# The attention pattern transposed as 32-bit words of two keys, and V for even and odd keys

**Trace summary.** The page is one execution under the profiler, slowest core; times in us unless marked ns, Lnnn a source line. Parts: engine busy times, 40 slices in busy tenths (PEclk is TensorE's granted clock), DMA queues, the critical chain, the costliest instruction groups (busy, mean ns, idle before and its releaser), DMA issues.

```text
span 605.6 us, 8209 instructions; the slowest of 8 cores (602.9 to 605.6 us)
## 1 busy us (share of the span) xinstructions
PE 458.7 (76%) x2688; PEld 294.9 (49%) x2688; DVE 472.2 (78%) x744; ACT 338.4 (56%) x668; POOL 269.3 (44%) x285
## 2 busy tenths in 40 slices
PE   1259145468523799999668999985979999599996
PEld 1124022134212356666445666653657766367775
DVE  4846997979998889999998699998969873753332
ACT  1048557576652777876536778773557544243431
POOL 1260873955735243546243226572252731515332
PEclk9999999999999989999778999997889999799999
DMA  4610631112200051211000442210024241016420
GB/s 138 122 41 2 197 102 52 54 52 56 87 0 0 3 120 52 52 45 36 14 1 2 105 86 53 46 46 1 0 65 101 41 101 31 0 40 147 91 58 20
DMA packets 24838, 34.24 MB, mean 57 GB/s; under 512 B 5914, under 2 KB 22234, under 8 KB 24666
## 3 DMA queue, kind: packets, MB, share of 16 engines
q1 hardware_dynamic: 23740, 33.46, 23.3%
q10 hardware_dynamic: 1056, 0.26, 0.2%
HBM read 32.42 MB, written 1.28 MB: 56 GB/s over the span
## 4 chain that ended last, share of the span: by engine, by line
PE 50%; DVE 32%; issue 6%; ACT 6%; DMA 2%; POOL 2%; ACTq 0%; DVEq 0%; SPq 0%; POOLq 0%
PE bank L611 23%; PE bank L640 13%; DVE q L1024 3%; DVE q L1190 3%; DVE ee L1171 3%; DVE rsum L1173 2%; DVE pf L1024 2%; PE bank L688 2%; PE bank L686 1%; ACT ee L815 1%; PE bank L671 1%; DVE th L1024 1%; PE bank L555 1%; DVE vt L1023 1%; DVE xq L1024 1%
## 5 line engine op out<-in xcount | busy, mean ns | idle before, releaser
L640 PE MATMUL bank<-w,uring 128*128 128x192 f32 x576 | 114.0, 337 | 0.0
L640 PEld LDWEIGHTS bank<-w,uring 128*128 128x128 f32 x576 | 101.2, 199 | 7.3 <-issue 1.9
L611 PE MATMUL bank<-tT,w1h 128*128 128x384 f16 x384 | 98.6, 340 | 1.5 <-ACT ai L829 1.5
L611 PE MATMUL bank<-tT,w1l 128*128 128x384 f16 x384 | 97.7, 337 | 0.0
L883 POOL TENSOR_TENSOR uring<-uring,lring 128x384 f32<-128x384 f32 x48 | 56.1, 1173 | 79.4 <-DVE uring L1296 47.6
L883 POOL TENSOR_TENSOR uring<-uring,wring 128x384 f32<-128x384 f32 x48 | 51.8, 1081 | 88.3 <-DVE uring L1296 86.3
L937 POOL TENSOR_SCALAR ee<-ee,rs 128x187 f32<-128x187 f32 x96 | 54.9, 590 | 61.6 <-DVE rs L1177 61.6
L1024 DVE TENSOR_SCALAR lring<-lring 128x384 f32<-128x384 f32 x96 | 38.6, 402 | 55.1 <-ACT lring L793 55.1
L793 ACT ACTIVATE lring<-bank,lift 128x384 f32<-128x384 f32 x96 | 55.7, 581 | 34.3 <-PE bank L611 33.3
L719 ACT ACTIVATE uring<-bank 128x384 f32<-128x384 f32 x96 | 46.9, 489 | 49.1 <-PE bank L611 49.0
L1296 DVE SCALAR_TENSOR_TENSOR uring<-uring,lring 128x384 f32<-128x384 f32 x96 | 67.4, 702 | 3.3
(11 more groups left out here) (191 smaller groups left out, 896.1 us busy)
## 6 DMA issues: line engine op xcount, KB each, us to landing
lring<-w_rows SPq DMA_DIRECT2D x96, 96.0 KB, 3.5
wring<-w_rows SPq DMA_DIRECT2D x96, 96.0 KB, 3.5
lring<-in_w SPq DMA_DIRECT2D x4, 768.0 KB, 5.5
uring<-in_w SPq DMA_DIRECT2D x4, 768.0 KB, 4.7
w<-in_w SPq DMA_DIRECT2D x1, 2304.0 KB, 9.3
x<-in_x SPq DMA_DIRECT2D x8, 192.0 KB
ee<-in_wqk SPq DMA_DIRECT2D x1, 960.0 KB, 7.5
out<-res SPq DMA_DIRECT2D x8, 96.0 KB
```

The lines of the kernel that those rows point to most:

```text
L611: last = mm(ps[:, 0:COLS], w[:, col:col + 128], T[:, j, :], start=n == 0, stop=n == 4)
L640: last = mm(o, slot_cols(u[t3 % RING][:, :], s), w2[:, t3, :], start=False, stop=t3 == TILES - 1, skip_group_check=True)
```

**Old kernel.**

| what | value |
|---|---|
| time, median of 2 runs | 609.13 us (608.29 to 609.98) |
| profiled execution: its time, and its span | 607.44 us, 605.6 us |
| busy: TensorE, VectorE, ScalarE, GpSimd | 458.7, 472.2, 338.4, 269.3 us |
| chain that ended last: TensorE, VectorE, issue, ScalarE | 50%, 32%, 6%, 6% |
| ScalarE copy of the pattern L837, 128x576 int16, x48 | 35.4 us, 738 ns each |
| TensorE products of pattern and V L671, x96 | 23.7 us, 282 ns each |

**Task.**

```
h = token_pool(x)                        # 375 rows -> 187 tokens of 192 channels
xq = round/clip to int8 steps of  layernorm(h) @ Wqkv.T + b      # q, k, v: 12 heads of 16
s  = fq(q @ k.T / 4);  p = log_int_softmax(s)                   # p is 0 or a power of two
o  = fq(p @ v);  h = h + fq(o @ Wproj.T + b)
h  = h + moe_ffn(layernorm(h))           # 16 experts, top 4, swiglu
```

**Modification.** The pattern tile gets rows of 188 (187 keys and a zero), and each pair of neighbouring keys is transposed as one 32-bit word: three transposes of 94 words in place of eight of 16-bit elements. ScalarE's copy separates the two halves of each word, so `pt` holds 94 rows with the even keys in columns 0 to 383 and the odd keys in 384 to 767. V is computed for even and for odd keys of each sequence, 94 rows each, from every second column of `xT`; it has no mask, and the factor 2^64 is folded into its scale and bias. The power tile is written to `pat` by the multiply before the mask, and the mask is made in place.

```diff
-        pat = sb("pat", [128, GW + 12], i16)
+        pat = sb("pat", [128, UNITS, PW], i16)          # PW = 188, PAIRS = 94
-        pt = [sb(f"pt{i}", [128, 288], f32) for i in range(2)]
+        pt = [sb(f"pt{i}", [128, COLS], f32) for i in range(2)]
-        pf = sb("pf", [128, 3, C], f32)
-        vf = pf
+        pf4 = sb("pf4", [128, 4, C], f32)
+        pf, vf = pf4[:, 0:3, :], pf4[0:PAIRS, :, :]
...
                 elif name in ("v0", "v1"):
-                    for s in ((0, 1) if name == "v0" else (2,)):
-                        o = B_M[:, 192 * (s % 2):192 * (s % 2) + 192]
+                    k0 = KEY_COL[int(name[1])]
+                    for odd in range(2):
+                        o = B_M[0:PAIRS, 192 * odd:192 * odd + 192]
                         for j in range(3):
-                            last = mm(o, slot_cols(xT[:, j, :], s), wqk[:, j // 2, 768:960], ...)
+                            last = mm(o, xT[:, j, k0 + odd:k0 + odd + PW - 1:2], wqk[:, j // 2, 768:960], ...)
...
-                            mm(o, V[:, b, 4 * g + i, :], P[:, 192 * b:192 * b + 192], start=True, stop=False)
-                            last = mm(o, V[:, 2 + b, 4 * g + i, :], P[:, 384:576],
-                                      start=False, stop=True)
+                            for odd in range(2):
+                                q0 = COLS * odd + 192 * b
+                                last = mm(o, V[0:PAIRS, 2 * b + odd, 4 * g + i, :], P[:, q0:q0 + 192],
+                                          start=odd == 0, stop=odd == 1)
...
-                        for n in range(2):
-                            w0, q0 = (3 * i + n) * UW, 384 + 64 * n
-                            nc.tensor.transpose(ps[:, 256 * n:256 * n + 128], src[:, w0 + main[n]:w0 + main[n] + 128],
-                                                id16[:])
-                            nc.tensor.transpose(ps[64 * n:64 * n + 64, q0:q0 + 128],
-                                                src[:, w0 + rest[n]:w0 + rest[n] + 64], id16[:])
-                        w0 = (3 * i + 2) * UW
-                        nc.tensor.transpose(ps[:, 128:256], src[:, w0 + main[1]:w0 + main[1] + 128], id16[:])
-                        nc.tensor.transpose(ps[:, 128:192], src[0:64, w0 + main[0]:w0 + main[0] + 128],
-                                            id16[0:64, 0:64])
-                        for n in range(2):
-                            rows, q0 = slice(64 * n, 64 * n + 64), 512 - 128 * n
-                            last = nc.tensor.transpose(ps[rows, q0:q0 + 64], src[rows, w0 + rest[n]:w0 + rest[n] + 64],
-                                                       id16[rows, rows])
+                        for s in range(3):
+                            w0 = (3 * i + s) * PAIRS
+                            last = nc.tensor.transpose(slot_cols(B_PT[0:PAIRS, 0:COLS], s), words[:, w0:w0 + PAIRS], id32[:])
...
-                        S.activation(pt[i % 2][:].bitcast(i16), B_PT[:, 0:288].bitcast(i16), ACT.Relu, bias=patlow[:]
-                                     ).then_inc(v_pt.sem, 1)
+                        S.activation(pt[i % 2][0:PAIRS, :].bitcast(i16).rearrange("p (w c) -> p w c", w=2),
+                                     B_PT[0:PAIRS, 0:COLS].bitcast(i16).rearrange("p (c w) -> p w c", w=2), ACT.Relu,
+                                     bias=patlow[0:PAIRS, :]).then_inc(v_pt.sem, 1)
...
-                            return vrow[:, j, :].unsqueeze(1).to_broadcast([128, 3, C])
+                            return vrow[0:PAIRS, j, :].unsqueeze(1).to_broadcast([PAIRS, 4, C])
...
-                ts(vf[:], vf[:], MAGIC, MAGIC, ALU.add, ALU.subtract).then_inc(a_v_dve.sem, 1)
+                ts(vf[:], vf[:], MAGIC * VLIFT, MAGIC * VLIFT, ALU.add, ALU.subtract).then_inc(a_v_dve.sem, 1)
-                ts(vf[:], vf[:], 127.0, -128.0, ALU.min, ALU.max).then_inc(a_v_dve.sem, 1)
-                ts(vt[par][:, 0:2, :, 0:DH], heads[:, 0:2], 2.0**64, None, ALU.mult)
-                for m in range(2):
-                    last = ts(vt[par][:, 2 + m, :, 0:DH], heads[:, 2], vmask[:, m:m + 1], None, ALU.mult)
-                last.then_inc(a_v_dve.sem, 1)
+                ts(vt[par][0:PAIRS, :, :, 0:DH], heads, 127.0 * VLIFT, -128.0 * VLIFT, ALU.min, ALU.max
+                   ).then_inc(a_v_dve.sem, 1)
...
+                ve.wait_ge(*v_pt_ps.at(b, 4 * (g - 1) + 3))
-                V.scalar_tensor_tensor(q1[:].bitcast(bf16), f4.bitcast(bf16), 6.0, ee[:], ALU.subtract, ALU.mult
+                V.scalar_tensor_tensor(pat[:, :, 0:UW].bitcast(bf16), f4.bitcast(bf16), 6.0, ee[:], ALU.subtract, ALU.mult
                                        ).then_inc(sem, 1)
                 ve.wait_ge(*b_back.at(b, f + B_T6))
-                ve.wait_ge(*v_pt_ps.at(b, 4 * (g - 1) + 3))
-                ts(pp[:, 0:GW].bitcast(u16), f4.rearrange("p u n -> p (u n)"), 0x7F80, 0, ALU.bitwise_and,
-                   ALU.bitwise_or).then_inc(sem, 1)
+                flat = pat[:].rearrange("p u n -> p (u n)").bitcast(u16)
+                ts(flat, flat, 0x7F80, 0, ALU.bitwise_and, ALU.bitwise_or).then_inc(sem, 1)
```

More of the change, by code:

```diff
@@ L43 @@
 HALF = (UW + 1) // 2
+PAIRS = (UW + 1) // 2
+PW = 2 * PAIRS
+VLIFT = 2.0**64
 SHARE = 4
@@ L117, in build @@
         lnscale = sb("lnscale", [128, 2], f32)
-        vmask = sb("vmask", [128, 2], f32)
         negh = sb("negh", [128, 4], f32)
@@ L134, in build @@
         hi, lo_rest, lo_main = split[:, :, 0:C], split[:, :, C:256], split[:, :, 256:384]
-        xT = sb("xT", [128, 3, COLS], f16)
+        xT = sb("xT", [128, 3, COLS + 2], f16)
         stats = sb("stats", [128, 3, 8], f32)
@@ L258, in build @@
         a_v_lin = Signal("a_v_lin", 2)
-        a_v_dve = Signal("a_v_dve", 3)
+        a_v_dve = Signal("a_v_dve", 2)
         b_sc_ps = Signal("b_sc_ps", 24)
@@ L457, in _ @@
                            (prow[:, 0, :], a["sp_row"].to_broadcast([128, C])),
-                           (prow[:, 1, :], a["bp_row"].to_broadcast([128, C])),
-                           (vmask[:], a["vmask"])])
+                           (prow[:, 1, :], a["bp_row"].to_broadcast([128, C]))])
             load_chunk(0)
@@ L554, in misc @@
                     for j in range(3):
-                        last = mm(B_M[:, 0:COLS], wqk[:, j // 2, f0:f0 + 128], xT[:, j, :], start=j == 0, stop=j == 2)
+                        last = mm(B_M[:, 0:COLS], wqk[:, j // 2, f0:f0 + 128], xT[:, j, 0:COLS], start=j == 0, stop=j == 2)
                     last.then_inc(a_qk_ps.sem, 1)
                 elif name in ("v0", "v1"):
-                    for s in ((0, 1) if name == "v0" else (2,)):
-                        o = B_M[:, 192 * (s % 2):192 * (s % 2) + 192]
+                    k0 = KEY_COL[int(name[1])]
+                    for odd in range(2):
+                        o = B_M[0:PAIRS, 192 * odd:192 * odd + 192]
                         for j in range(3):
-                            last = mm(o, slot_cols(xT[:, j, :], s), wqk[:, j // 2, 768:960], start=j == 0, stop=j == 2)
+                            last = mm(o, xT[:, j, k0 + odd:k0 + odd + PW - 1:2], wqk[:, j // 2, 768:960],
+                                      start=j == 0, stop=j == 2)
                     last.then_inc(a_v_ps.sem, 1)
@@ L663, in body @@
                         V = vt[bv % 2]
-                        P = pt[i % 2][:].bitcast(bf16)
+                        P = pt[i % 2][0:PAIRS, :].bitcast(bf16)
                         if i == 0:
                             pe.wait_ge(*v_lin.at(bv, g - 1))
-                            pe.wait_ge(*a_v_dve.at(bv, 2))
+                            pe.wait_ge(*a_v_dve.at(bv, 1))
                         pe.wait_ge(*v_pt.at(bv, 4 * g + i))
@@ L674, in body @@
                         last.then_inc(v_av_ps.sem, 1)
                     for bv, g, i in v_steps(k, t):
-                        pp = pat
-                        ps = B_PT[:].bitcast(f16)
-                        src = pp[:].bitcast(f16)
+                        words = pat[:].rearrange("p u n -> p (u n)").bitcast(f32)
                         pe.wait_ge(*b_back.at(bv, NB * g + B_PAT))
                         pe.wait_ge(*v_pt.at(bv, 4 * g + i - 1))
-                        main, rest = (0, REST), (128, -PAD)
@@ L744, in body @@
                             n = 2 - i
-                            S.copy(xT[:, 2 * i:2 * i + n, :].bitcast(f32), B_M[:, 0:192 * n].rearrange(
+                            S.copy(xT[:, 2 * i:2 * i + n, 0:COLS].bitcast(f32), B_M[:, 0:192 * n].rearrange(
                                 "p (s c) -> p s c", s=n)).then_inc(a_xT.sem, 1)
@@ L763, in body @@
                                 if runs(k):
-                                    sc.wait_ge(*a_v_dve.at(k, 2))
+                                    sc.wait_ge(*a_v_dve.at(k, 1))
                             n = 2 - i
-                            S.copy(pf[:, 2 * i:2 * i + n, :], B_M[:, 0:192 * n].rearrange("p (s c) -> p s c", s=n)
```

(21 more changed lines are left out.)

**Forecast.** The prediction took TensorE, running its queue in program order, and VectorE together to bound the kernel. 609.1 us less 8 for the transposes, less 2 for V, plus 1 for the copy gave about 600 us, between 592 and 607.

**Effect.** New time over old: 0.9882, so faster.

| | time, us | against the kernel before |
|---|---|---|
| before | 608.66 | |
| after | 601.38 | ratio 0.9882, 95% interval 0.9868 to 0.9896: 7.3 us less |

Some executions ran slower, with one die behind the other (one of 11 after, 623.34 us): medians in this document count all executions, ratios and intervals the others alone, so the two can differ by some tenths of a microsecond.

The account below looks back on a forecast made before the run.

Parts of the forecast that it names:

- The set: One head's transposes on TensorE: three 32-bit ones take 0.45 us in place of 1.11 us, 0.66 us less per head.
- the sets held about 26 us of the path: Between 230 and 530 us, the whole sets of eight transposes hold about 26 us of the chain.
- only about half of this would reach the end: Of 15 us taken from the path by shorter transposes, about half is given back, leaving 8 us.
- The reason for the half: Where TensorE and VectorE are both full, VectorE has little to spare, and the softmax keeps its length.
- 2.2 us to spare in 60 us: VectorE's idle time in a 60 us window where both engines are full, used for giving back about half.
- The step that failed is the term for V: VectorE's work on V goes from three passes to two, 0.5 us less for each of four blocks, 2 us.
- The 1 us for ScalarE's longer copy: ScalarE's pattern copy grows about 0.15 us per head over 0.74 us; 1 us lost where the next product waits.
- The way to the other side: Copy of every second 16-bit word takes 1.3 us, not 0.74 us; 48 times 0.2 us give 618 us; no own chance.

**Why the prediction was nearly right, and where it missed.**

The main cause: the change makes a head's set of transposes of the softmax pattern 0.75 us shorter on TensorE (1.12 us to 0.37 us), and this makes the kernel 7.3 us faster, 608.66 us to 601.38 us. With everything of the change kept and five idle transposes of alternating tile shape added to each head, so that a set took 1.09 us again, the kernel took 610.5 us (ratio to before 1.0031, interval 1.0018 to 1.0044). With the pattern's part of the change alone (the 32-bit transposes, their layout and the longer copy) it took 599.6 us (ratio 0.9850), with V's part alone 608.7 us (ratio 0.9990).

Forecast were 600.0 us in a range from 592 to 607; measured were 601.4 us. Step by step:

- The set was put at 0.45 us, from 32-bit transposes that load 16 columns of weights. It measured 0.37 us with 94 columns: the load of the next weights runs beside the transpose before it. A nearer row stood in the trace before: three 32-bit transposes with 128 columns of weights stand from 244.57 to 244.90 us, 0.33 us.
- That the sets held about 26 us of the path between 230 and 530 us was right: the chain of waits before has 26.0 us of them, and 4.9 us after. With the real 0.37 us the sets lost 67% of their length, not 60%.
- That only about half of this would reach the end, because VectorE is almost as full, came true in size: 8 us were forecast, less 1 us for the copy, and the pattern's part alone, copy included, brought 9.3 us, from 608.90 to 599.56 us. In the traces of before and after 7.4 us are gained between 198 and 506 us and 0.3 us between 61 and 198 us, where only attention runs and VectorE is busy for 128 of 140 us from 60 to 200 us.
- The reason for the half, VectorE's work on the path, held in kind. The chain went from 50% TensorE and 32% VectorE to 28% and 50%, and the kernel after without VectorE's mask pass over the pattern, 13.5 us of its work, took 592.3 us, 9.1 us less than with it. But the number behind it, 2.2 us to spare in 60 us, holds from 350 to 410 us alone. From 198 to 506 us VectorE was idle for 39 us before, and for 30 us of the 301 us that this stretch takes after. That 26 us of returned TensorE time (35 heads of 0.75 us) bring 7 us and not more was therefore not derived; that the half came so near was in part luck.
- The step that failed is the term for V: two VectorE passes instead of three (five instructions before, two after), 0.5 us less for each of four blocks, 2 us in all. V's part alone gave a ratio of 0.9990 (0.9979 to 1.0000), about 0.6 us, at most 1.3 us by the interval. The instructions themselves shrank more than I had said, from 17.6 us to 7.7 us over four blocks, but all of VectorE's tensor_scalar instructions together only from 217.9 us to 215.8 us with V's part alone (217.8 us with the whole change), median over the cores. In the first block the passes behind V took back 3.3 of the 4.0 us while GpSimd was working for most of that time. In the later blocks TensorE set the pace of the kernel with V's part alone (50% of the chain), which would hide a gain of VectorE too; the two were not told apart.
- The 1 us for ScalarE's longer copy was too much: it takes 0.89 us for 0.74 us, and cutting it back to 0.74 us moved the end from 601.4 to 601.0 us, inside the interval.
- The way to the other side, a copy of every second word at 1.3 us, did not come: 0.89 us.

The sum came within 1.4 us because its misses cancel: the pattern's part with its copy brought 9.3 us where 7 us were forecast, and V's part brought nothing clear where 2 us were.

**What to carry to other kernels.**

Price a group of small matmuls by the distance from start to start in the trace, and look at the tile shape of each neighbour before replacing or adding any: in this kernel five idle transposes a head cost 1.3 us in one shape and 9.1 us in two. Where two engines share the bound, shortening one brings only part of its time; here 26 us of TensorE brought 7 us, and a 13.5 us cut on VectorE afterwards brought 9. And before counting a removed VectorE pass as time, check whether GpSimd is busy beside it, since its length may move on to the next pass.

**What the hardware showed that was not expected.**

**A change of tile shape costs more than a transpose.** A 16-bit transpose of 128 columns came 0.055 us after its neighbour when both had weights of 128*128, and 0.16 to 0.18 us when the shapes alternated between 128*128 and 128*64. With the same number of added transposes a head's set took 0.65 us in one shape and 1.09 us in two. That the change costs, and not the narrow shape itself, is seen on the products of pattern and V, with 32 columns of weights and 192 moving ones (TensorE, kernel before):

```profile
323.23 0.25 PE L671 MATMUL bank<-pt,vt 128*32 128x192 bf16 x1
323.31 0.25 PE L672 MATMUL bank<-pt,vt 128*32 128x192 bf16 x1
323.49 0.23 PE L686 MATMUL bank<-id,pat 128*128 128x128 f16 x1
```

Among themselves they come 0.08 us apart, as products of 192 columns with 128*128 weights do (L561, 0.08 us); the step to 128*128 takes 0.18 us. Not every change costs: three 32-bit transposes with 64 columns of weights, behind a product with 128*128, lost nothing against three with 128 columns (both 0.49 us, at 248.24 and 244.57 us), and why is open. From 94 to 128 columns nothing was lost: three 32-bit transposes of 94 columns took 0.37 us, whether 16-bit ones of 128 columns followed or a product. The weight loads show where the time goes. In the kernel before each load starts with the transpose that uses it, 0.16 us after the load before, although it takes only 0.10 us (weight loads of TensorE, kernel before):

```profile
319.03 0.10 PEld L686 LDWEIGHTS bank<-id,pat 128*128 128x128 f16 x1 [0.16 <-issue]
319.20 0.11 PEld L688 LDWEIGHTS bank<-id,pat 128*64 128x64 f16 x1
319.37 0.10 PEld L686 LDWEIGHTS bank<-id,pat 128*128 128x128 f16 x1
```

For neighbours of one shape the next load ran under the current transpose, 0.055 us behind the one before though it too takes 0.10 us; with the five of one shape added, all five loads take 0.37 us:

```profile
320.42 0.37 PEld L690 LDWEIGHTS bank<-id,pat 128*128 128x128 f16 x5
```

The Trainium skill's page "TensorEngine Tiling (Array Packing)", section Key Properties, says that changing the tiling mode, not just the tile, drains TensorE; by that rule the traces agree for 16-bit weights, at about 0.1 us for each change here (0.16 less 0.055).

**A 32-bit transpose took about twice a 16-bit one.** Three with 94 columns of 32-bit weights took 0.37 us together, 0.12 us each, against 0.055 us for a 16-bit one of 128 columns among neighbours of its shape. Each word carries two keys, so the packing by itself saved little; what it did away with is the mixture of shapes. Eight 16-bit transposes of one shape would take 0.44 us by these 0.055 us, an estimate, between the 1.12 us before and the 0.37 us after.

**VectorE and GpSimd stretch each other.** The mask pass over 128x2256 elements took 0.75 us in seven of twelve groups and 1.33 to 2.06 us in the others; in the trace after the seven overlap no instruction of GpSimd, and the five lie wholly beside such instructions. GpSimd's product of 128x384 elements for the expert network (L876) takes 1.0 us in the median and 3.2 us in seven of 96 cases, each of them beside a VectorE pass of 2.5 us that reads two tiles. The Trainium skill's page "SBUF — State Buffer", section "Who interferes with whom", says that VectorE instructions in a 2-port mode and GpSimd exclude each other on a shared pair of ports for a whole instruction; the stretched mask passes agree, since GpSimd was busy beside each of them. That the port is the cause, and not something else that both use, was not isolated here.
